# The sum over states of a Mamba scan made of accumulating transposes on TensorE

### What is the reference?

```python
xc = silu(conv_b + causal_conv(xi, conv_w))            # 512 channels
dbl = xc @ x_proj_w.T                                  # dt rank 16, B and C of 16 states
dt = softplus(dbl[..., :16] @ dt_proj_w.T + dt_proj_b)
dA = exp(dt[..., None] * A)                            # [b, l, 512, 16]
dBu = (dt * xc)[..., None] * Bm[:, :, None, :]
def step(h, inp):
    dA_t, dBu_t, C_t = inp
    h = dA_t * h + dBu_t
    return h, einsum('bdn,bn->bd', h, C_t)             # sum over the 16 states
y = ys + xc * D
y = y * silu(z)
out = y @ out_proj_w.T
```

### Which lines change?

The state sum no longer streams `h` against a stationary identity. Each 128x128 block of `h` becomes the stationary operand, the identity streams, and the matmul is marked as a transpose; four such transposes for each state accumulate the sum, turned, in `psy`. ScalarE copies the turned sum to `yt` in SBUF, four transposes turn it back into the same bank, and VectorE's gate reads it in slot 7 instead of slot 3. The term `xc * D` is made by ScalarE (`xd`) and enters as the first four transposes. The table `taps` loses its fifth matrix.

```diff
--- before.py
+++ after.py
@@ -45,8 +45,8 @@
         dt_w = sb("dt_w", [DBL, DI])
         out_w = sb("out_w", [P, 2, NJ, D])
         ident = sb("ident", [P, P])
-        taps = sb("taps", [P, 2, NJ, 5, P])
-        small = sb("small", [P, 2, NJ, 2])
+        taps = sb("taps", [P, 2, NJ, 4, P])
+        small = sb("small", [P, 2, NJ, 3])
         a_neg = sb("a_neg", [P, 2, NJ, NS])
         xi = sb("xi", [P, NJ, L + 6])
         xc = x_cols[:].rearrange("p u (j l) -> p u j l", l=L)
@@ -61,6 +61,8 @@
         da = ps("da", [P, 2, NP, L])
         dtx = ps("dtx", [P, 1, L])
         dtx_sb = sb("dtx_sb", [P, 2, L])
+        xd = sb("xd", [P, L])
+        yt = sb("yt", [P, LT, P])
         psy = ps("psy", [P, 2, L])
         rot = ps("rot", [P, L])
 
@@ -91,6 +93,9 @@
         scanned = sem("scanned")
         p_ready = sem("p_ready")
         summed = sem("summed")
+        xd_ready = sem("xd_ready")
+        y_kept = sem("y_kept")
+        y_turned = sem("y_turned")
         y_gated = sem("y_gated")
         ys_first = sem("ys_first")
         ys_done = sem("ys_done")
@@ -275,11 +280,23 @@
                     if s == 0:
                         if NJ * i + j >= 2:
                             pe.wait_ge(y_gated, NJ * i + j - 1)
-                        pe.matmul(bank, taps[:, i % 2, j, 4, :], xc[:, i % 2, j, :], start=True, stop=False)
+                        pe.wait_ge(xd_ready, NJ * i + j + 1)
+                        for t in range(LT):
+                            pe.matmul(bank[:, t * P:(t + 1) * P], xd[:, t * P:(t + 1) * P], ident[:],
+                                      start=(t == 0), stop=False, is_transpose=True, skip_group_check=True)
                     pe.wait_ge(p_ready, n + 1)
                     for e in range(NP):
-                        mm = pe.matmul(bank, ident[:], h[:, n % HB, e, :], start=False, stop=(s == NG - 1 and e == NP - 1))
+                        for t in range(LT):
+                            mm = pe.matmul(bank[:, t * P:(t + 1) * P], h[:, n % HB, e, t * P:(t + 1) * P], ident[:],
+                                           start=False, stop=(s == NG - 1 and e == NP - 1), is_transpose=True,
+                                           skip_group_check=True)
                     mm.then_inc(summed, 1)
+
+                def turn_y(jj):
+                    pe.wait_ge(y_kept, jj + 1)
+                    for t in range(LT):
+                        mm = pe.transpose(psy[:, jj % 2, t * P:(t + 1) * P], yt[:, t, :], ident[:])
+                    mm.then_inc(y_turned, 1)
 
                 pe.wait_ge(x_loaded, 16)
                 pe.wait_ge(w_loaded[0], 16)
@@ -321,7 +338,10 @@
                                 in_proj(i + 1, q - 20)
                         if i >= 1 and 12 <= q < 16:
                             out_proj(i - 1, (q - 12) // 2, q % 2)
+                        if q % NG == 3 and NJ * i + q // NG >= 1:
+                            turn_y(NJ * i + q // NG - 1)
                         state_sum(i, q)
+                turn_y(NU * NJ - 1)
                 for g in range(2):
                     out_proj(NU - 1, g, 0)
                     out_proj(NU - 1, g, 1)
@@ -411,6 +431,19 @@
                         ins = act.activation(da[:, n % 2, e, at:at + L - 1], dt[:, u, j, at:at + L - 1], ACT.Exp,
                                              scale=a_neg[:, u, j, NP * s + e:NP * s + e + 1])
                     ins.then_inc(da_full, 1)
+
+                def keep_y(jj):
+                    act.wait_ge(summed, NG * (jj + 1))
+                    if jj >= 1:
+                        act.wait_ge(y_turned, jj)
+                    act.copy(yt[:], psy[:, jj % 2, :].rearrange("p (t c) -> p t c", t=LT)).then_inc(y_kept, 1)
+
+                def skip(jj):
+                    i, j = divmod(jj, NJ)
+                    act.wait_ge(xc_ready, i + 1)
+                    if jj >= 1:
+                        act.wait_ge(summed, NG * (jj - 1) + 1)
+                    act.activation(xd[:], xc[:, i % 2, j, :], ACT.Copy, scale=small[:, i % 2, j, 2:3]).then_inc(xd_ready, 1)
 
                 def keep_product(jj):
                     act.wait_ge(dtx_pool, jj + 1)
@@ -441,6 +474,7 @@
                 magnitude(0, 1)
                 exp_negative(0, 1)
                 act.wait_ge(a_ready, 2)
+                skip(0)
                 for i in range(NU):
                     for q in range(QN):
                         decay(i, q)
@@ -475,6 +509,11 @@
                                 silu_gate(i + 1)
                         if i % 2 == 1 and q in (17, 19):
                             keep_out(i - 1, (q - 17) // 2)
+                        if q % NG == 4 and NJ * i + q // NG >= 1:
+                            keep_y(NJ * i + q // NG - 1)
+                        if q % NG == 5 and NJ * i + q // NG + 1 < NU * NJ:
+                            skip(NJ * i + q // NG + 1)
+                keep_y(NU * NJ - 1)
 
             @block.vector
             def _(dve):
@@ -522,7 +561,7 @@
 
                 def gate(i, j):
                     u = i % 2
-                    dve.wait_ge(summed, QN * i + NG * (j + 1))
+                    dve.wait_ge(y_turned, NJ * i + j + 1)
                     dve.wait_ge(gz_ready, i + 1)
                     dve.tensor_tensor(gz[:, u, j, :], gz[:, u, j, :], psy[:, (NJ * i + j) % 2, :], ALU.mult)\
                         .then_inc(y_gated, 1)
@@ -556,7 +595,7 @@
                             first_softplus(1)
                         if i + 1 < NU and q >= QN - 2:
                             clear_edge(i + 1, q - (QN - 2))
-                        if q % NG == 3 and n >= NG:
+                        if q % NG == 7 and n >= NG:
                             gate((n // NG - 1) // NJ, (n // NG - 1) % NJ)
                         if i + 1 < NU and q == QN - 4:
                             softplus(i + 1)
@@ -3438,8 +3477,8 @@
         "x": i["x"].reshape(TOK, D), "xT": transposed(i["x"]),
         "in_w": both(lambda p: k_tiles(i[p + "in_proj_w"].T)), "xp_w": both(lambda p: k_tiles(np.roll(i[p + "x_proj_w"].T, -DTR if p.endswith("bwd_") else 0, axis=1))),
         "dt_w": both(lambda p: i[p + "dt_proj_w"].T), "out_w": both(lambda p: k_tiles(i[p + "out_proj_w"].T)),
-        "small": both(lambda p: channels(np.stack([i[p + "conv_b"], i[p + "dt_proj_b"]], 1))),
-        "taps": both(lambda p: diagonals(np.concatenate([i[p + "conv_w"], i[p + "D"][:, None]], 1))),
+        "small": both(lambda p: channels(np.stack([i[p + "conv_b"], i[p + "dt_proj_b"], i[p + "D"]], 1))),
+        "taps": both(lambda p: diagonals(i[p + "conv_w"])),
         "a_log": both(lambda p: channels(i[p + "A_log"])), "gb": rows("L0_attn_ln_gamma", "L0_attn_ln_beta"),
 
         "ctx": i["ctx_1024"].reshape(TOK, D), "ctxT": transposed(i["ctx_1024"]), "mask": i["mask_BxSxS2_bk1"],
```

### Where does the old version spend its time?

How to read it: one execution, slowest core, us unless ns; L and a number is a source line. 1 busy time by engine, 2 the same in 40 slices (tenths; PEclk the granted TensorE clock), 3 DMA queues, 4 the chain that set the end, 5 groups by cost and what they waited for, 6 DMA issues and landing times. The chain is left out here.

```text
span 2730.0 us, 46981 instructions
## 1 busy us (share of the span) xinstructions
PE 2431.0 (89%) x18466; PEld 1468.1 (54%) x18466; DVE 1752.3 (64%) x3198; ACT 1356.3 (50%) x2386; POOL 1149.8 (42%) x612
## 2 busy tenths in 40 slices
PE   5989999999998779999898799999979897788899
PEld 2334344343443334454545588999944555577557
DVE  2789989999899947787777641111145657467533
ACT  4566575665656437767675431111236666332331
POOL 2789889889898913434343301222120000200030
PEclk8989999999998999999999899999989999899999
DMA  5030230312304063534344334555320000200030
GB/s 222 1 131 15 109 117 23 124 41 99 124 9 162 0 177 70 95 82 96 77 81 99 68 131 170 184 177 189 125 77 1 1 1 1 86 17 2 1 110 32
DMA packets 125819, 227.16 MB, mean 83 GB/s; under 512 B 7616, under 2 KB 97216, under 8 KB 109472
## 3 DMA queue, kind: packets, MB, share of 16 engines
q1 hardware_dynamic: 121856, 213.91, 25.1%
q0 software_dynamic: 3744, 10.23, 1.0%
HBM read 201.70 MB, written 22.41 MB: 82 GB/s over the span
## 5 line engine op out<-in xcount | busy, mean ns | idle before, releaser
L208 POOL TENSOR_TENSOR m_h<-m_h,m_bc 128x1024 f32<-128x1024 f32 x256 | 611.9, 2408 | 81.1 <-DVE m_h L521 81.1
L521 DVE TENSOR_TENSOR_SCAN m_h<-m_da,m_h 128x1024 f32<-128x1024 f32 x256 | 578.2, 2275 | 42.9 <-ACT m_da L411 42.9
L281 PE MATMUL m_psy<-m_h,m_ident 128*128 128x512 f32 x1024 | 495.8, 617 | 23.6 <-POOL m_h L208 23.6
L411 ACT ACTIVATE m_da<-x_rows,m_a_neg 128x511 f32<-128x511 f32 x512 | 330.7, 680 | 158.1 <-DVE m_h L521 154.9
L281 PEld LDWEIGHTS m_psy<-m_h,m_ident 128*128 128x128 f32 x1024 | 197.0, 197 | 293.7 <-issue 238.5
L940 POOL TENSOR_SCALAR c_pr<-c_pr,c_share 128x512 f32<-128x512 f32 x128 | 200.0, 1563 | 363.0 <-DVE c_share L1222 363.0
L508 DVE TENSOR_TENSOR m_h<-m_dtx,m_bc 128x1024 f32<-128x1024 f32 x192 | 231.8, 1208 | 28.1 <-PE m_psy L281 21.7
L227 PE MATMUL m_rot<-early_ctx,early_w 128*128 128x512 f32 x240 | 132.2, 679 | 62.7 <-ACT m_gz L387 43.8
L1105 ACT ACTIVATE c_pr<-c_pr,c_low 128x512 f32<-128x512 f32 x256 | 180.9, 707 | 2.9 <-DVE c_low L1214 2.7
L986 PE MATMUL c_psS<-c_kT,c_qT 64*128 64x512 f32 x512 | 146.6, 650 | 33.0 <-DVE c_low L1214 29.1
L1111 ACT ACTIVATE c_pr<-c_pr,c_share 128x512 f32<-128x512 f32 x128 | 92.3, 721 | 160.3 <-DVE c_share L1222 159.8
(11 more groups left out here) (396 smaller groups left out, 3960.5 us busy)
## 6 DMA issues: line engine op xcount, KB each, us to landing
m_bc<-bc_dram SPq DMA_DIRECT2D x32, 2048.0 KB, 7.6
e_up<-in_up SPq DMA_DIRECT2D x39, 1024.0 KB, 5.0
c_vr<-v_dram SPq DMA_DIRECT2D x128, 256.0 KB, 5.1
v_dram<-c_stage SPq DMA_DIRECT2D x32, 256.0 KB, 2.1
e_down<-in_down SPq DMA_DIRECT2D x8, 1024.0 KB, 12.5
e_down<-y_dram SPq DMA_DIRECT2D x8, 512.0 KB, 7.9
h_w<-in_w SPq DMA_DIRECT2D x2, 2048.0 KB, 13.6
m_taps<-in_taps SPq DMA_DIRECT2D x1, 2560.0 KB, 12.0
```

What stands on the lines that cost most here:

```text
L208: pool.tensor_tensor(hq, hq, bc[:, 1, NP * s:NP * (s + 1), :], ALU.mult).then_inc(p_ready, 1)
L281: mm = pe.matmul(bank, ident[:], h[:, n % HB, e, :], start=False, stop=(s == NG - 1 and e == NP - 1))
L411: ins = act.activation(da[:, n % 2, e, at:at + L - 1], dt[:, u, j, at:at + L - 1], ACT.Exp, scale=a_neg[:, u, j, NP * s + e:NP * s + e + 1])
L521: dve.tensor_tensor_scan(flat, decay, flat, 0.0, ALU.mult, ALU.add).then_inc(scanned, 1)
```

### What were the times without the change?

| what | before |
|---|---|
| time, median of 3 runs | 2732.24 us |
| time of the profiled execution | 2731.79 us |
| span in its profile | 2730.0 us |
| mean granted TensorE clock over the span | 0.966 of full speed |
| VectorE busy between 360 and 460 us | 93.55 us |
| TensorE busy between 360 and 460 us | 93.00 us |
| GpSimd busy between 360 and 460 us | 89.32 us |
| ScalarE busy between 360 and 460 us | 63.97 us |
| first and last start of a scan | 50.5 and 951.4 us |

### What happened to the run time?

Run time went down by 1.3%.

| what | before | after |
|---|---|---|
| time, median of 4 runs | 2731.86 us | 2697.35 us (2693.42 to 2699.24) |
| ratio, 95% interval | | 0.987 (0.9855 to 0.9886) |
| time of the profiled execution | 2731.79 us | 2693.42 us |
| span in its profile | 2730.0 us | 2691.6 us |
| last start of a scan | 951.4 us | 910.3 us |

The kernel is 34.5 us faster by the medians and 38.4 us by the two profiled spans; the profiled execution of the changed kernel is the fastest of its four. In the two profiled executions the last scan starts 41.1 us earlier, so the gain lies in the scan stage.

A forecast was written before the change was run, and what follows sets the result against it. The prediction took VectorE's recurrence to pace the scan stage, with TensorE nearly full in units with projections. Recovered waits of 22 + 10 + 17 us, less 8 us for ScalarE, made 41 us, so 2691 us, range 2668 to 2716.

The forecast's parts named there:

- What bounds the stage: Scan stage: VectorE's recurrence sets the pace, 24.83 us per eight steps; TensorE is nearly full in units with projections.
- The price of a transpose: TensorE, state sum: eight transposes need about 1.0 us a step against 1.75 us before, gaining 0.7 us a step.
- turning y back: TensorE, each group: turning the summed output back costs 0.4 us net, taken off the gain of 24 us a unit.
- The wait for a state buffer: VectorE waiting for a buffer that TensorE has not summed yet: nearly all of 21.7 us recovered, 22 in the total.
- The decays: VectorE waiting for decays from ScalarE: 15 to 20 of 42.9 us recovered, as ScalarE waits in order for TensorE's projections.
- The charge for the added operations: ScalarE, two new operations a group, near 0.6 and 0.7 us: mostly hidden, costing 5 to 9 us over seven units.
- The out projections: VectorE waiting for out projections in the scan stage: 10 of 14.4 us recovered.
- The ends of the stage: Scan stage: the turn back lengthens its end by 1.5 us; the smaller load of taps gives about as much back.
- The sum: Whole kernel: 22 + 10 + 17 - 8 = 41 us gained, so 2691 us.
- The way to a slower time: ScalarE's added 41 us delays decays in full, TensorE's clock falls, only 21.7 us return: 2751 us; chance of slower 0.07.

### Why was the prediction right, and which terms were off?

The forecast was 2691 us, in a range from 2668 to 2716, and 0.88 for faster; the measured 2697.35 us lies in the range. The main cause of the gain is the one forecast: the sum over states takes less time on TensorE. With that time put back by needless extra transposes, 16 a step, and everything else of the change kept, the kernel took 2731.87 us, the time before the change (2732.7 us beside it). With plain matmuls and half of the sum left out, and nothing else of the change, it took 2698.57 us.

- **What bounds the stage.** The prediction read VectorE as the pace and TensorE as nearly full. Both hold, in different slots. Where a projection shares the slot, TensorE needed 1.72 + 1.72 = 3.44 us a step, more than the 3.10 us of VectorE (24.83 us for eight steps in the last unit, where it never waits), and set the pace. After the change it needs 2.59 us there, and VectorE sets the pace. With 14 transposes a step in the mean, a step took 3.25 us there and 14 of the 34.5 us were lost (2711.43 us).
- **The price of a transpose.** Forecast about 1.0 us for the eight of a step, a gain of 0.7 us; at the full clock they took 0.87 us against 1.72 us for the plain sum, a gain of 0.85. Part of them ran at the lower clock, and by busy time over all 256 steps (495.8 us before, 310.5 after) the gain is 0.72 us a step: the forecast's figure, but not for its reason. Two small sums of this step were off: 0.7 us for 32 steps is 22 us a unit and not 24, and turning y back was put at 0.4 us a group net, while its four transposes and the four of the D term start over 0.43 us each, together what the diagonal matmul took (0.85 us).
- **The wait for a state buffer, 22 us counted as recovered.** It fell by 17.6 us (21.7 to 4.1). But the prediction added it to the decays as if the two were separate, and they are not: with a seventh buffer in the kernel before, this wait vanished, the wait for decays rose from 42.9 to 61.1 us, and the time stayed at 2732.62 us (2733.37 us beside it).
- **The decays, 15 to 20 us recovered less 5 to 9 for ScalarE's added operations.** Net they gave 13.1 us (42.9 to 29.8), where about 9 were forecast. The way was as told: ScalarE works in the order of its instructions, and it waited 79.8 us for TensorE's convolutions before, 11.5 us after. The charge for the added operations was not found: with one of the two made once in place of 32 times the kernel took 2695.14 us and VectorE waited 31.0 us for decays, and with neither of them, in the kernel with half of the sum, 29.6 us. The intervals of the times leave a few us open. Of the 29.8 us that are left some 21 lie at the ends of units, up to 3.15 us at a time, where ScalarE loads its tables and runs Silu.
- **The out projections, 10 us.** This is the step that failed: 3.0 us came (14.4 to 11.4). Of the 14.4 us, 3.83 + 3.93 = 7.8 us stood behind the last scan, where TensorE has nothing but the out projection to do and the change takes nothing away. There the wait even grew, to 6.24 + 3.93 us; up to the last scan it fell from 6.6 to 1.3 us.
- **The ends of the stage.** Forecast were 1.5 us for the turn back at the end, and about as much back from the smaller load of the tables. In the traces the time from the last scan to the last gate grew by 1.1 us, and the first scan starts 0.3 us earlier.
- **The sum.** 41 us forecast, 38.4 us by the spans and 34.5 us by the medians. In the profiled executions the three waits gave 17.6 + 13.1 + 3.0 = 33.7 us where the forecast had 22 + 9 + 10: the out projections lacked 7.0 and the buffers 4, and the decays gave 4 more. Among the rest up to 38.4 us are small terms that the forecast left out: VectorE's wait for ScalarE's copy of the product that the inflow needs (`dtx`, 4.5 to 2.3 us) and 2.1 us less busy time of VectorE. That the total came so near is in part the luck of misses that offset each other.
- **The way to a slower time.** It had ScalarE's added operations delay the decays in full, which the waits do not show, while TensorE's clock falls with the lighter load. The clock did fall, from 0.97 to 0.88 between 160 and 760 us. VectorE's waits fell all the same, with TensorE now busy for 490 of these 600 us in place of 560; what the lower clock cost there is not known, as no run here has the lighter load at the full clock.

Such an end of a unit in ScalarE's timeline of the changed kernel, 4.5 us from the first row to the next decay:

```profile
269.33 1.28 ACT L412 ACT_TABLE_LOAD   x1
270.62 1.92 ACT L412 ACTIVATE m_gz<-m_gz 128x2048 f32<-128x2048 f32 x1
272.56 1.28 ACT L431 ACT_TABLE_LOAD   x1
273.86 2.52 ACT L431 ACTIVATE m_da<-x_rows,m_a_neg 128x511 f32<-128x511 f32 x4
```

The two rows of the out projection behind the last scan, first of the kernel before, then of the changed kernel (TensorE's timeline):

```profile
961.19 3.69 PE L267 MATMUL m_rot<-m_out_w,m_gz 128*128 128x256 f32 x16 [0.82 <-issue]
```

```profile
921.21 6.10 PE L272 MATMUL m_rot<-m_out_w,m_gz 128*128 128x256 f32 x16 [0.83 <-issue]
```

The same 16 matmuls take 2.4 us longer: the granted clock was 1.00 while they ran before and 0.60 after, where TensorE had been busy for 34.7 of the 52 us from 860 to 912 us. That is most of the 3.5 us which the stage gives back between its last scan and the next stage's first instruction (41.1 us ahead, then 37.6).

### What carries over to other kernels?

Compare engines slot by slot and not by their shares of the stage: TensorE's 93% and VectorE's 92% were averages over slots in which one or the other held the pace, and the gain is only what lifts the slower of the two, down to the next one's pace. Waits of different engines on one late engine are not separate sums; a buffer more took 21.7 us of them away and the time stayed the same. When an experiment is to put a cost back by needless work, take its unit price from the trace first: at 14 transposes a step the test was undecided, at 16 it settled the question.

### What did the runs show of the hardware?

At the full clock a 128-column float32 transpose with a new stationary block each time starts every 0.109 us (16 in 1.74 us), and such transposes accumulate in PSUM, as the changed kernel's sum does; a plain float32 matmul of 512 columns takes two records of 0.43 us. Per column of output that is 0.85 against 1.68 ns, a factor of two.

The Trainium skill, "TensorE: Matmul & The Clock Gate", section "LDWEIGHTS (loading the stationary operand)", gives the load of a stationary block as its columns divided by 1.2, in nanoseconds. For 128 columns that makes an estimate of 107 ns. The spacing of 0.109 us at the full clock is close to it. But where the granted clock was 0.50, eight transposes of the changed kernel took 1.71 us, 0.214 us each, twice that, so the traces do not show that the weight loads set the pace.

The granted clock fell with the work: 0.97 before, 0.88 after the change and with half of the sum left out, and 0.98 with the transposes refilled to 16, all between 160 and 760 us. The input projections of the changed kernel ran slower, 748 ns in the mean for a record against 677 ns in that stretch, and the stage was still 41 us shorter. The one place where these traces show the fall in the time is the end of the stage, in the 6.10 us out projection.
